# Thirteen warm-up matmuls on the preamble's zeros, and the input's two halves on one DMA queue

## The chip, the cores and the metric

One Trainium2 chip, all 8 of its cores. Each core computes one of the eight sequences of 512 tokens; nothing is exchanged between them. The metric is the device time of one execution in microseconds (us), that of the slowest core. It is given as the median of several runs.

## What is computed

A parallel block on x of shape (8, 512, 128), float32. `_L0_attn_ref` is attention with 16 heads of 8 channels, with a layer norm of its own; `_L0_ffn_ref` is a feed-forward part in the manner of RWKV, which mixes each token with the one before it.

```python
x = L0_attn_z
xn = _layernorm(x, axis=-1)
x = x + _L0_attn_ref(xn, ...) + _L0_ffn_ref(xn, ...)
# attention, in short
zn = layernorm(xn) * ln_w + ln_b
q, k, v = split(zn @ W_qkv + b_qkv)          # 16 heads, 8 channels each
attn = softmax(q @ k.T * 8 ** -0.5)
out = xn + (attn @ v) @ W_proj + b_proj
# feed-forward, in short
xr, xk = mu * x + (1 - mu) * x_prev          # one mu for each
out = sigmoid(xr @ W_r) * (relu(xk @ W_k) ** 2 @ W_v)
```

## The kernel before

It is written engine by engine, with semaphores by hand: each engine's block is a fixed sequence, and `wait_ge` lines are the only thing that orders engines against each other. A core does these stages.

1. **Loads.** SP issues on its queue z's first half (L285, two of the four tiles of 128 tokens), the weights w_q and w_k (L286, 128 KB), the five other weights (L287, 320 KB) and the row constants (L288, 128 KB with their broadcast). ScalarE issues on its own queue z's second half (L343) and the column constants (L345).
2. **Warm-up.** TensorE waits for a tile `warm` that VectorE sets to zero (L673, L509) and multiplies it with itself ten times (`warm_up`, L502 to L505). The results go to a bank that is overwritten later. Float32 matmuls are two instructions each in the trace, each with a weight load of its own; transposes are one. `times` is WARM_UP, a constant at L44.
3. **Statistics.** VectorE computes mean and variance of each tile (L678 to L686), half by half; GpSimd raises the variances to the power -1/2 (L314); VectorE writes the normed tiles zn (L608).
4. **Transposes and projections.** TensorE transposes zn (`turn_zn`, L516), ScalarE copies the halves out with ln_w and ln_b (L352), and TensorE makes the first halves of q and k and the second half of q for the first two head groups (`first_q`, `first_k`, all through L458). VectorE splits k and q in a high and a low float16 part (`k_high`, L622; `q_low`, L614; L626) and shuffles them into stacks (L633).
5. **Values and scores.** TensorE waits for the other weights (L535), makes the values' product (L537, through L462), and then the first scores (L417) and the second half of k.
6. **Attention.** 32 steps: scores for two heads of one key tile (L434), exp on ScalarE (L381), probabilities times values (L452). The jobs of the feed-forward part lie between the steps by the table AFTER_STEP.
7. **End.** Heads are divided by their sums, projected and added; two stores. A last check decides whether an exact version must run, which it doesn't with these inputs.

TensorE's own order around the change is

```python
pe.wait_ge(s_warm_in, 1)
warm_up(WARM_UP)
pe.wait_ge(s_ident, 2)
turn_zn(0); turn_zn(1)
pe.wait_ge(s_w_first, 2)
first_q(0); first_k(0); first_q(1)
pe.wait_ge(s_w, 16)
by_tokens(V_BANK, zn_T, w_v, range(NT), 0).then_inc(s_v_ps, 1)
```

The preamble, ahead of all this, writes a few constants of one element per partition (among them the zeros `const-float32-0.0`), and a barrier of all engines follows it.

Of the kernel before, what the change touches and what calls it, by code (L numbers as in the profile page):

```python
# [13 lines left out]
P = 128  # L14
# [3 lines left out]
NT = T // P  # L18
# [8 lines left out]
PAIR = 2  # L27
# [13 lines left out]
EXP_SCALE = SCALE / GROW ** 2  # L41
SHIFT = 60.0
DEN_MIN, DEN_MAX = 1e-27, 1e28
WARM_UP = 10  # L44
FIRST = 2 * PAIRS


# [14 lines left out]
def build(nc, z, w_all, cols, rows, out):  # L62
    with ExitStack() as ctx:
        def sb(name, shape, dt=F32):
            return ctx.enter_context(nc.sbuf_tensor(name, shape, dt))

        def sem(name):
            return ctx.enter_context(nc.semaphore(name))


        z_sb = sb("z_sb", [P, NT, D])
# [5 lines left out]
        row_sb = sb("row_sb", [P, 2, D])  # L77

        ident = sb("ident", [P, P])
        warm = sb("warm", [P, P])  # L80
        ones = sb("ones", [P, 1])
        minus_half = sb("minus_half", [P, NT])
        one_minus_mu = sb("one_minus_mu", [P, 2])
# [55 lines left out]
        bank = ctx.enter_context(nc.psum_tensor("bank", [P, 8, T], F32))  # L139
        S, J, O = 0, 4, 6  # L140
# [11 lines left out]
        s_z = [sem(f"z_half{i}_loaded") for i in range(2)]  # L152
# [8 lines left out]
        s_bias = sem("bias_of_q_and_mu_steps_done")  # L161
        s_w_first = sem("weights_of_first_pair_done")
        s_w_second = sem("weights_of_second_pair_done")
        s_warm_in = sem("operand_of_warm_up_set")

        s_bn = sem("bn_stats_done")
        s_mv = sem("mean_var_done")
# [65 lines left out]
        def half(i):  # L233
            return slice(i * HT, (i + 1) * HT)
# [4 lines left out]
        def tiles_of(i):  # L239
            return slice(i * HTILES, (i + 1) * HTILES)  # L240
# [4 lines left out]
        def step_banks(s):  # L245


            first = J if s == STEPS - 1 else S + PAIR * (PAIRS - 1 - s % PAIRS)
            return [first + i for i in range(PAIR)]

        def step_done(s):

            return s + 1 + FIRST - PAIRS
# [6 lines left out]
        def first_weights(x):  # L260


            return (w_first[:, x, :].rearrange("p (j r c) -> p j r c", j=GH, r=PARTS),
                    w_sb[:, (W_Q, W_K)[x], :].rearrange("p (j pr c) -> p j pr c", j=GH, pr=NPG)[:, :, 0, :].unsqueeze(2)
                    .to_broadcast([P, GH, PARTS, PAIR_G * DH]))
# [6 lines left out]
        def again_if_needed(eng):  # L272
            eng.wait_ge(s_redo, 1)
            again = eng.alloc_register("again")
            eng.reg_load(again, redo[0:1, 0:1])
            return again
# [4 lines left out]
        @block.sync  # L281
        def _(sp):
            z_tok = z.rearrange("(p t) d -> p t d", t=NT)
            out_tok = out.rearrange("(p t) d -> p t d", t=NT)
            sp.dma_start(z_sb[:, tiles_of(0), :], z_tok[:, tiles_of(0), :]).then_inc(s_z[0], 16)  # L285
            sp.dma_start(w_sb[:, 0:W_V, :], w_all[:, 0:W_V, :]).then_inc(s_w_qk, 16)  # L286
            sp.dma_start(w_sb[:, W_V:, :], w_all[:, W_V:, :]).then_inc(s_w, 16)  # L287
            sp.dma_start(row_sb[:, :, :], rows.partition_broadcast(P)).then_inc(s_rows, 16)  # L288
            for i in range(2):
                sp.wait_ge(s_y, (1, len(Y_PARTS))[i])  # L290
                sp.dma_start(out_tok[:, tiles_of(i), :], y_sb[:, tiles_of(i), :]).then_inc(s_store, 16)
            again = again_if_needed(sp)
            sp.wait_ge(s_store, 32)
            with sp.If_ne(again, 0):
                sp.wait_ge(s_x_y, 1)
                sp.dma_start(out_tok, y_sb[:, :, :]).then_inc(s_store, 16)
                sp.wait_ge(s_store, 48)
# [42 lines left out]

        @block.scalar
        def _(act):
            act.dma_start(z_sb[:, tiles_of(1), :], z.rearrange("(p t) d -> p t d", t=NT)[:, tiles_of(1), :])\  # L343
                .then_inc(s_z[1], 16)
            act.dma_start(col_sb[:, :], cols).then_inc(s_cols, 16)  # L345
            act.wait_ge(s_w_qk, 16)
            for x in range(2):
                nc.scalar.activation(*first_weights(x), ACT.Copy, scale=GROW).then_inc(s_w_first, 1)  # L348
            act.wait_ge(s_cols, 16)
            def zn_turned(i):  # L350
                act.wait_ge(s_zn_ps, i + 1)
                nc.scalar.activation(zn_T[:, half(i)], bank[:, ZN_BANK[i], 0:HT], ACT.Identity, scale=ln_w, bias=ln_b)\  # L352
                    .then_inc(s_zn_T, 1)

            def q_high(i):

                act.wait_ge(s_q_ps, i + 1)
                nc.scalar.activation(q_hi[:, half(i)], bank[:, Q0[i], 0:HT], ACT.Identity, scale=low,  # L358
                                     bias=b_q_low[:, 0:1]).then_inc(s_q_hi0, 1)

            for i in range(2):
                zn_turned(i)
            act.wait_ge(s_bias, 2)
            for i in range(2):
                q_high(i)

            for n in range(FIRST):
                i, pair = divmod(n, PAIRS)
                first = step_banks(pair)[0]
                act.wait_ge(s_scores, n + 1)  # L370
                nc.scalar.activation(probs[:, 0, PAIR * pair:PAIR * (pair + 1), half(i)],  # L371
                                     bank[:, first:first + PAIR, half(i)], ACT.Exp, scale=EXP_SCALE, bias=-SHIFT)\
                    .then_inc(s_probs, 1)
            for s in range(PAIRS, STEPS - PAIRS):
                u, pair = divmod(s, PAIRS)
                heads = slice(PAIR * pair, PAIR * (pair + 1))
                first = step_banks(s)[0]
                if u >= SLOTS:
                    act.wait_ge(s_pv, pv_done(u - SLOTS))
                act.wait_ge(s_scores, step_done(s))  # L380
                nc.scalar.activation(probs[:, u % SLOTS, heads, :], bank[:, first:first + PAIR, :], ACT.Exp,  # L381
                                     scale=EXP_SCALE, bias=-SHIFT).then_inc(s_probs, 1)
                if s == GATE_STEP:
                    act.wait_ge(s_r_ps, 1)
                    nc.scalar.activation(gate[:, :], bank[:, JOB_BANK["ffn_r"], :], ACT.Tanh, scale=0.5)\
                        .then_inc(s_gate, 1)
            u = UNITS - 1
            act.wait_ge(s_pv, pv_done(u - SLOTS))
            act.wait_ge(s_scores, step_done(STEPS - 1))
            for i in range(2):  # L390
                nc.scalar.activation(  # L391
                    probs[:, u % SLOTS, :, half(i)], bank[:, J - PAIR:J + PAIR, half(i)], ACT.Exp, scale=EXP_SCALE,
                    bias=-SHIFT).then_inc(s_probs, 1)

            again = again_if_needed(act)
            with act.If_ne(again, 0):
                for e in range(H):
                    act.wait_ge(s_x_max, 2 * e + 2)
                    for qt in range(NT):
                        nc.scalar.activation(probs[:, 0, qt, :], bank[:, S + qt, :], ACT.Exp, scale=SCALE,  # L400
                                             bias=x_bias[:, qt:qt + 1], accum_out=x_den[:, qt:qt + 1])\
                            .then_inc(s_x_probs, 1)
# [3 lines left out]
        def _(pe):  # L406
# [93 lines left out]
                        mm.then_inc(s_v_ffn, 1)  # L500

            def warm_up(times):  # L502
                for i in range(times):
                    mm = nc.tensor.matmul(bank[:, S + PAIR + i % PAIR, 0:P], warm[:, :], warm[:, :], start=True, stop=True)  # L504
                return mm  # L505


            skips_exact = pe.mark_branch_hint_location()
            pe.wait_ge(s_warm_in, 1)  # L509
            warm_up(WARM_UP)  # L510
            pe.wait_ge(s_ident, 2)

# [52 lines left out]
            with nc.body("pe_exact", valid_engines=[mybir.EngineType.PE]):  # L565
                pe.wait_ge(s_y, len(Y_PARTS))
                for e in range(H):
                    g, j = divmod(e, GH)
                    if j == 0:
                        for x, w in enumerate((W_Q, W_K)):  # L570
                            for i in range(GH):
                                at = GH * DH * i + DH * g
                                mm = nc.tensor.matmul(bank[CW * i:CW * i + DH, J + x, :], w_sb[:, w, at:at + DH], zn_T[:, :],
                                                      start=True, stop=True)
# [5 lines left out]
                    for qt in range(NT):  # L580
                        mm = nc.tensor.matmul(bank[:, S + qt, :], x_q[rows_of, tile(qt)], x_k[rows_of, :], start=True,
                                              stop=True)
                    mm.then_inc(s_x_scores, 1)
                    pe.wait_ge(s_x_probs, NT * (e + 1))
                    for qt in range(NT):
                        for kt in range(NT):
                            mm = nc.tensor.transpose(bank[:, O, tile(kt)], probs[:, 0, qt, tile(kt)], ident[:, :])
                        mm.then_inc(s_x_turned, 1)
                        pe.wait_ge(s_x_copied, NT * e + qt + 1)
                        for kt in range(NT):  # L590
                            mm = nc.tensor.matmul(bank[:, O + 1, qt * DH:(qt + 1) * DH], x_probs_T[:, tile(kt)],
                                                  v_sb[:, kt, e, 0:DH], start=kt == 0, stop=kt == NT - 1)
                        mm.then_inc(s_x_pv, 1)
                pe.wait_ge(s_x_heads, H)
                for t in range(NT):
                    mm = nc.tensor.transpose(bank[:, J, tile(t)], x_msa[:, t, :], ident[:, :])
# [8 lines left out]
        def _(dve):  # L605
# [57 lines left out]
            def heads_normed(g, n, blocks):  # L663
# [5 lines left out]
                nc.vector.tensor_tensor(msa[:, blocks, DH * g:DH * (g + 1)], o_T[:, g % 2, blocks, 0:DH],  # L669
                                        rden.unsqueeze(2).to_broadcast([P, blocks.stop - blocks.start, DH]), ALU.mult)\  # L670
                    .then_inc(s_msa, 1)

            nc.vector.memset(warm[:, :], 0.0).then_inc(s_warm_in, 1)  # L673

            for i in range(2):
                dve.wait_ge(s_z[i], 16)
# [178 lines left out]
```

## Time and profile before

| | |
|---|---|
| time, median of 3 runs | 53.37 us (53.35 to 53.52) |
| the profiled execution's own time | 53.62 us |
| its span on the slowest core (core 0) | 51.8 us |
| spans of the eight cores | 50.0 to 51.8 us |
| busy share of the span on core 0 | TensorE 85%, ScalarE 69%, VectorE 55%, GpSimd 18% |
| chain that ended last, by engine | VectorE 40%, TensorE 24%, ScalarE 17%, issue 7%, DMA 6% |

The span runs from the first to the last instruction of a core; the execution's time is longer by what lies around it. Times in the rows are counted from the span's start. A row of a timeline gives start, duration, engine, line, operation, the tensors written and read, the count, and in brackets how long the engine was idle before and what ended the idling. PE is TensorE, PEld its weight loads, DVE VectorE, ACT ScalarE, POOL GpSimd, SP SyncE; a q behind an engine's name is its sequencer. The granted clock is a share of TensorE's full 2.4 GHz.

### The profile page before, as it was taken

Reading aid. Unit: us, or ns where it says so; the run is one execution under the profiler, and the core shown is the slowest. Engines: PE = TensorE matmul, PEld = TensorE weight load, DVE = VectorE, ACT = ScalarE, POOL = GpSimd, SP = SyncE. Lnnn points to the kernel's source line nnn. Section 1 sums busy time; section 2 is a strip of 40 time slices with the busy share of each in tenths; the row PEclk is TensorE's granted clock in tenths of the full one; section 3 lists DMA queues with packets and bytes.
Section 4 is the critical chain, followed back from the end, with each engine's and each line's share of the span. In section 5 each row is a group of like instructions: output and inputs, shape, how many; then the busy total and the mean of one; then the engine's idle time right before and its main releaser. Section 6 shows DMA issues by size and latency. Waiting matters only on the chain.

```text
span 51.8 us, 861 instructions; the slowest of 8 cores (50.0 to 51.8 us)
## 1 busy us (share of the span) xinstructions
PE 43.8 (85%) x306; PEld 19.7 (38%) x306; DVE 28.5 (55%) x92; ACT 35.6 (69%) x42; POOL 9.6 (18%) x21
## 2 busy tenths in 40 slices
PE   1999589998999878999859999997999889873910
PEld 1999248773422012142041313415151322411600
DVE  1009840299999999898993005900019800059860
ACT  0723053449797999997997789599998999950000
POOL 4951996000004950000000000800000000000000
PEclk9999999999999999999999999999999999999997
DMA  0497200000000000000000000000000000000032
GB/s 0 91 274 190 77 30 0 0 0 0 0 0 6 0 0 13 0 0 0 0 0 0 0 0 0 0 0 0 0 13 6 0 0 0 0 0 0 0 125 77
DMA packets 1156, 1.17 MB, mean 23 GB/s; under 512 B 256, under 2 KB 1024, under 8 KB 1152
## 3 DMA queue, kind: packets, MB, share of 16 engines
q1 hardware_dynamic: 864, 0.98, 7.2%
q10 hardware_dynamic: 288, 0.14, 1.2%
q8 instruction: 2, 0.03, 0.2%
q14 instruction: 2, 0.02, 0.1%
HBM read 0.86 MB, written 0.26 MB: 22 GB/s over the span
## 4 chain that ended last, share of the span: by engine, by line
DVE 40%; PE 24%; ACT 17%; issue 7%; DMA 6%; POOL 1%; DVEq 0%; ACTq 0%; POOLq 0%
ACT probs L381 16%; PE bank L452 9%; DMA z_sb<-z 6%; DVE rows_qk L639 5%; PE bank L458 4%; PE bank L462 4%; PE bank L434 3%; DVE mixed L739 3%; DVE q_st L652 3%; PE bank L491 2%; DVE k_st L655 2%; DVE q_hi L649 2%; DVE k_hi L622 2%; DVE k_st L633 2%; DVE xn L608 2%
## 5 line engine op out<-in xcount | busy, mean ns | idle before, releaser
L381 ACT ACTIVATE probs<-bank 128x1024 f32<-128x1024 f32 x28 | 27.0, 1026 | 2.3 <-PE bank L434 1.9
L452 PE MATMUL bank<-probs,v_sb 128*32 128x512 f32 (+1 forms) x160 | 17.2, 517 | 0.5 <-ACT probs L391 0.3
L434 PE MATMUL bank<-q_st,k_st 32*128 32x512 f16 x60 | 10.6, 385 | 1.2 <-ACT probs L381 1.0
L434 PEld LDWEIGHTS bank<-q_st,k_st 32*128 32x128 f16 x60 | 2.6, 91 | 14.8 <-ACT probs L381 9.3
L452 PEld LDWEIGHTS bank<-probs,v_sb 128*32 128x32 f32 x160 | 3.5, 108 | 5.4 <-issue 2.7
L504 PE MATMUL bank<-warm 128*128 128x128 f32 x20 | 4.6, 429 | 1.0 <-DVE warm L673 1.0
L504 PEld LDWEIGHTS bank<-warm 128*128 128x128 f32 x20 | 4.3, 331 | 1.0 <-DVE warm L673 1.0
L458 PE MATMUL bank<-zn_T,w_first 128*128 128x256 f32 x8 | 3.5, 584 | 0.2 <-ACT zn_T L352 0.2
L338 POOL TENSOR_TENSOR k_act<-k_relu 128x512 f32<-128x512 f32 x1 | 1.0, 1041 | 13.6 <-DVE k_relu L743 13.6
L748 DVE SCALAR_TENSOR_TENSOR ffn<-gate,bank 128x512 f32<-128x512 f32 x1 | 0.7, 687 | 5.0 <-PE bank L462 5.0
L758 DVE STREAM_TRANSPOSE o_T<-bank 128x256 f32<-128x256 f32 x2 | 0.9, 450 | 4.6 <-PE bank L452 4.6
L743 DVE TENSOR_SCALAR k_relu<-bank 128x512 f32<-128x512 f32 x1 | 0.7, 692 | 4.1 <-PE bank L491 4.1
L622 DVE TENSOR_SCALAR k_hi<-bank,col_sb 128x128 f16<-128x128 f32 (+1 forms) x3 | 1.2, 390 | 2.9 <-PE bank L458 2.9
L333 POOL TENSOR_TENSOR y_part<-z_sb,xn 128x512 f32<-128x512 f32 x1 | 1.3, 1283 | 7.7 <-DVE xn L608 7.7
L639 DVE STREAM_SHUFFLE rows_qk<-bank 128x512 int32<-128x512 int32 x4 | 2.7, 732 | 0.0
L678 DVE BATCH_NORM_STATS2 bn<-z_sb 128x6 f32<-128x128 f32 x4 | 1.0, 282 | 3.0 <-DMA z_sb<-z 3.0
L352 ACT ACTIVATE zn_T<-bank,col_sb 128x256 f32<-128x256 f32 x2 | 1.1, 564 | 2.1 <-PE bank L516 2.1
L371 ACT ACTIVATE probs<-bank 128x512 f32<-128x512 f32 x4 | 2.1, 594 | 0.6 <-PE bank L417 0.6
L458 PEld LDWEIGHTS bank<-zn_T,w_first 128*128 128x128 f32 x8 | 2.1, 292 | 0.9 <-issue 0.4
L348 ACT ACT_TABLE_LOAD x1 | 1.3, 1283 | 1.6 <-PEq L848 1.6
L358 ACT ACTIVATE q_hi<-bank,b_q_low,col_sb 128x256 f16<-128x256 f32 x2 | 1.1, 564 | 1.8 <-PE bank L458 1.8
L462 PE MATMUL bank<-w_sb,msa_T 128*128 128x128 f32 x8 | 1.4, 300 | 1.0 <-DVE msa_T L763 0.9
(71 smaller groups left out, 52.1 us busy)
## 6 DMA issues: line engine op xcount, KB each, us to landing
w_sb<-w_all SPq DMA_DIRECT2D x1, 320.0 KB, 4.8
out<-y_sb SPq DMA_DIRECT2D x2, 128.0 KB, 1.7
z_sb<-z ACTq DMA_DIRECT2D x1, 128.0 KB, 3.4
z_sb<-z SPq DMA_DIRECT2D x1, 128.0 KB, 3.2
w_sb<-w_all SPq DMA_DIRECT2D x1, 128.0 KB, 3.3
row_sb<-rows SPq DMA_DIRECT2D x1, 128.0 KB, 5.6
col_sb<-cols ACTq DMA_DIRECT2D x1, 5.5 KB, 3.4
```

Of the source, the lines that this page charges most:

```text
L333: nc.gpsimd.tensor_tensor(y_part[:, :, :], z_sb[:, :, :], xn[:, :, :], ALU.add).then_inc(s_base, 1)
L371: nc.scalar.activation(probs[:, 0, PAIR * pair:PAIR * (pair + 1), half(i)], bank[:, first:first + PAIR, half(i)], ACT.Exp, scale=EXP_SCALE ...
L381: nc.scalar.activation(probs[:, u % SLOTS, heads, :], bank[:, first:first + PAIR, :], ACT.Exp, scale=EXP_SCALE, bias=-SHIFT).then_inc(s_pr ...
L434: mm = nc.tensor.matmul(bank[:, at, :], k_st[own, g, tile(kt)], q_st[own, g, :], start=True, stop=True)
L452: mm = nc.tensor.matmul(bank[CW * j:CW * (j + 1), at, 0:tokens.stop - tokens.start], v_sb[:, kt, GH * g + j, :], probs[:, u % SLOTS, j, to ...
L458: return nc.tensor.matmul(bank[:, at, to], w, zn_T[:, half(i)], start=True, stop=True)
L462: mm = nc.tensor.matmul(bank[:, at, tile(to0 + n)], of[:, tile(t)], w, start=True, stop=True)
L504: mm = nc.tensor.matmul(bank[:, S + PAIR + i % PAIR, 0:P], warm[:, :], warm[:, :], start=True, stop=True)
L622: nc.vector.tensor_scalar(k_hi[:, a:b], k_keys(a, b), low, None, ALU.mult).then_inc(s_k_hi, 1)
L639: nc.vector.stream_shuffle(rows_qk[:, g2, x, :].bitcast(I32), bank[:, JOB_BANK["qk"], :].bitcast(I32), rows_from).then_inc(s_qk_rows, 1)
L652: nc.vector.scalar_tensor_tensor(q_st[:, g, :], q_rows, bias, q_hi[:, :], ALU.add, ALU.subtract)\
L739: nc.vector.scalar_tensor_tensor(mixed[:, i, :], xn_T[:, P:P + T], col_sb[:, C_MU + i:C_MU + i + 1], mix_t[:, i, :], ALU.mult, ALU.add).th ...
```

## The change

The warm-up reads the preamble's zeros, broadcast from one element per partition, in the place of a tile of its own, so that tile, VectorE's memset, the semaphore and the wait are gone. There are 13 warm-up matmuls. z's second half moves from ScalarE's queue to SP's, behind the first half; w_q and w_k follow it; SP then waits until the second half has landed before it issues the other weights and the row constants.

```diff
-WARM_UP = 10
+WARM_UP = 13
...
-        warm = sb("warm", [P, P])
...
-        s_warm_in = sem("operand_of_warm_up_set")
...
-            sp.dma_start(z_sb[:, tiles_of(0), :], z_tok[:, tiles_of(0), :]).then_inc(s_z[0], 16)
+            for i in range(2):
+                sp.dma_start(z_sb[:, tiles_of(i), :], z_tok[:, tiles_of(i), :]).then_inc(s_z[i], 16)
             sp.dma_start(w_sb[:, 0:W_V, :], w_all[:, 0:W_V, :]).then_inc(s_w_qk, 16)
+            sp.wait_ge(s_z[1], 16)
             sp.dma_start(w_sb[:, W_V:, :], w_all[:, W_V:, :]).then_inc(s_w, 16)
             sp.dma_start(row_sb[:, :, :], rows.partition_broadcast(P)).then_inc(s_rows, 16)
...
-            act.dma_start(z_sb[:, tiles_of(1), :], z.rearrange("(p t) d -> p t d", t=NT)[:, tiles_of(1), :])\
-                .then_inc(s_z[1], 16)
             act.dma_start(col_sb[:, :], cols).then_inc(s_cols, 16)
...
             def warm_up(times):
+                zeros = nc.const_aps.tensor(0.0, [P, P])
                 for i in range(times):
-                    mm = nc.tensor.matmul(bank[:, S + PAIR + i % PAIR, 0:P], warm[:, :], warm[:, :], start=True, stop=True)
-                return mm
+                    nc.tensor.matmul(bank[:, S + PAIR + i % PAIR, 0:P], zeros, zeros, start=True, stop=True)
...
-            pe.wait_ge(s_warm_in, 1)
             warm_up(WARM_UP)
             pe.wait_ge(s_ident, 2)
...
-            nc.vector.memset(warm[:, :], 0.0).then_inc(s_warm_in, 1)
```

SP's own order at its start, with what each instruction waits for, before:

```order
L281 UNCONDITIONAL_BRANCH [waits barrier_Pool_Activation_PE_DVE_SP_release]
L285 DMA z_sb<-z 128x256
L286 DMA w_sb<-w_all 128x256
L287 DMA w_sb<-w_all 128x640
L288 DMA row_sb<-rows 128x256
```

and with the change:

```order
L279 UNCONDITIONAL_BRANCH [waits barrier_Pool_Activation_PE_DVE_SP_release]
L284 DMA z_sb<-z 128x256 x2
L285 DMA w_sb<-w_all 128x256
L287 DMA w_sb<-w_all 128x640 [waits z_half1_loaded]
L288 DMA row_sb<-rows 128x256
```

z's second half has moved in front of w_q and w_k, and the two last loads stand behind a wait for it. TensorE's order from its start to the values' product, before:

```order
L508 BRANCH_PREFETCH_HINT
L504 MATMUL bank<-warm 128x128 [waits operand_of_warm_up_set]
L504 MATMUL bank<-warm 128x128 x9
L516 MATMUL bank<-ident,zn 128x128 [waits zn_tiles_done,ident_steps_done]
L516 MATMUL bank<-ident,zn 128x128 [waits zn_tiles_done] x3
L458 MATMUL bank<-zn_T,w_first 128x256 [waits zn_T_halves_done,weights_of_first_pair_done]
L458 MATMUL bank<-zn_T,w_first 128x256 [waits zn_T_halves_done] x2
L462 MATMUL bank<-w_sb,zn_T 128x128 [waits other_weights_loaded]
```

and with the change:

```order
L506 BRANCH_PREFETCH_HINT
L503 MATMUL bank<-const-float32-0.0 128x128 x13
L513 MATMUL bank<-ident,zn 128x128 [waits zn_tiles_done,ident_steps_done]
L513 MATMUL bank<-ident,zn 128x128 [waits zn_tiles_done] x3
L456 MATMUL bank<-zn_T,w_first 128x256 [waits zn_T_halves_done,weights_of_first_pair_done]
L456 MATMUL bank<-zn_T,w_first 128x256 [waits zn_T_halves_done] x2
L460 MATMUL bank<-w_sb,zn_T 128x128 [waits other_weights_loaded]
```

The first matmul has lost its wait and three have been added; what follows is the same, two or three lines higher in the file.

## Rows read from the trace of the kernel before

**Rows 1.** Span and mean granted clock of each core.

```profile
core 0: 51.8 us, clock 0.995
core 1: 50.7 us, clock 1.000
core 2: 51.8 us, clock 0.967
```

**Rows 2.** Chain that ended last on core 0: start us, us, what.

```profile
0.73 3.22 DMA z_sb<-z
...
3.97 0.49 DVE bn L678 x2
...
6.32 0.67 PE bank L516 x2
...
7.80 2.06 PE bank L458 x4
...
9.98 0.35 DVE k_hi L622
```

**Rows 3.** Timeline of core 1, from warm-up to values' product.

```profile
1.04 4.64 PE L504 MATMUL bank<-warm 128*128 128x128 f32 x20 [1.04 <-DVE warm L673]
...
6.32 1.21 PE L516 MATMUL bank<-ident,zn 128*128 128x128 f32 x4 [0.64 <-DVE zn L608]
...
7.62 1.53 PE L458 MATMUL bank<-zn_T,w_first 128*128 128x256 f32 x6
...
8.87 0.35 DVE L622 TENSOR_SCALAR k_hi<-bank,col_sb 128x128 f16<-128x128 f32 x1 [1.73 <-PE bank L458]
8.99 1.05 PE L462 MATMUL bank<-w_sb,zn_T 128*128 128x128 f32 x8
```

**Rows 4.** Timelines of core 2 (four rows) and core 3 (three).

```profile
1.04 3.93 PE L504 MATMUL bank<-warm 128*128 128x128 f32 x20 [1.04 <-DVE warm L673]
...
6.23 1.21 PE L516 MATMUL bank<-ident,zn 128*128 128x128 f32 x4 [1.25 <-DVE zn L608]
...
7.53 2.90 PE L458 MATMUL bank<-zn_T,w_first 128*128 128x256 f32 x6
...
9.72 0.35 DVE L622 TENSOR_SCALAR k_hi<-bank,col_sb 128x128 f16<-128x128 f32 x1 [2.67 <-PE bank L458]
...
1.04 4.18 PE L504 MATMUL bank<-warm 128*128 128x128 f32 x20 [1.04 <-DVE warm L673]
...
6.02 1.17 PE L516 MATMUL bank<-ident,zn 128*128 128x128 f32 x4 [0.80 <-DVE zn L608]
...
7.33 1.53 PE L458 MATMUL bank<-zn_T,w_first 128*128 128x256 f32 x6
```

**Rows 5.** Core 2, stretch 8 to 9 us: busy times, granted clock, DMA share, GB/s.

```profile
8.00:9.00 1.00, 1.00 (x4) 0.73 (x3) 0.00 (x0) 0.22 (x2) 0.50 (x3) 0.50 0.00 0
```

**Rows 6.** Core 0: VectorE's rows in the timeline, and durations of the warm-up's instructions.

```profile
0.82 0.17 DVE L673 MEMSET warm<- 128x128 f32 x1 [0.82 <-PEq L848]
...
4.79 0.48 DVE L678 BATCH_NORM_STATS2 bn<-z_sb 128x6 f32<-128x128 f32 x2
...
L504 PE MATMUL bank<-warm x20: 421/421/579, 1.0 to 5.3; 128*128 128x128 f32 x20
```

**Rows 7.** Core 0's issue of L287; DMA issues (KB, us to landing): core 0, last row core 7.

```profile
1.64 0.42 SPq L287 DMA_DIRECT2D w_sb<-w_all  x1
...
w_sb<-w_all SPq DMA_DIRECT2D x1, 320.0 KB, 4.8
out<-y_sb SPq DMA_DIRECT2D x2, 128.0 KB, 1.7
z_sb<-z ACTq DMA_DIRECT2D x1, 128.0 KB, 3.4
...
w_sb<-w_all SPq DMA_DIRECT2D x1, 128.0 KB, 3.3
...
w_sb<-w_all SPq DMA_DIRECT2D x1, 320.0 KB, 6.3
```

## The prediction

> **What bounds the kernel now.** I read the spans of the eight cores first [rows 1]. The time is that of the slowest core, and the cores fall into two kinds: 0 and 2 end at 51.8 us, core 1 at 50.7. They run the same program, so whatever parts them is worth about 1.1 us to the metric, and a fix counts only if it helps every core of the slow kind.
>
> The chain of waits of core 0 [rows 2] tells where to look. It starts with 3.22 us of z's first half, goes through VectorE's statistics from 3.97, reaches TensorE's transposes of zn at 6.32 and its first three projections at 7.80, and gives VectorE its first k product at 9.98 (the instruction that writes k_hi). From there VectorE is the chain up to 26 us. I take the start of that k_hi as a milestone: what follows it takes 51.8 - 9.98 = 41.8 us on core 0 and 50.7 - 8.87 = 41.8 us on core 1 [rows 1 to 3]. So nearly the whole difference arises before the milestone, and so does everything this change touches.
>
> The timelines of cores 1, 2 and 3 [rows 3, 4] show where. On core 1 the transposes start at 6.32, as on core 0, and the milestone comes 2.55 us later; on core 0 it comes 3.66 us later, on core 2 3.49 us. The granted clock in [rows 5] explains core 2: 0.50 (the 1.2 GHz level) from 8 to 9 us, where core 1's mean over its whole span is 1.000 (2.4 GHz) [rows 1]. On core 0 the records never show the lower level there, but its projections tell the same: the four matmuls ahead of the milestone fill 2.06 us of its chain, where all six of core 1's are done in 1.53 [rows 2, 3].
>
> What did TensorE do before? There are two ways into the slow kind. On core 2 the ten warm-up matmuls (20 instructions) ran partly fast, 3.93 us against 4.64 on core 1. They ended early, TensorE then sat idle for 1.25 us until zn came, and the clock fell under the projections, 2.90 us instead of 1.53. Core 3 ran its warm-up partly fast too (4.18), idled 0.80 us and kept the clock: 1.53 [rows 4]. On core 0 all 20 ran at one slow pace, with a median of 421 and a minimum of 421 ns [rows 6], and the fast clock came only after the projections; core 1, with the same times up to its transposes, got it before them. The engine's clock moves at moments that differ from core to core, and with ten matmuls some core of eight ends badly.
>
> **The change part by part.**
>
> *Start of the warm-up.* Now it waits for VectorE's memset: 0.82 + 0.17, start at 1.04 [rows 6]. Without the wait the first matmul can start when TensorE leaves the same barrier. No row shows that moment; VectorE leaves it at 0.82, and 1.04 is the other end. I take 0.85, nearest to VectorE's row: 0.19 earlier, with 0 to 0.22 as bounds. The memset itself is worth nothing to VectorE, which then idles until z comes at about 4 us.
>
> *Three more matmuls.* They are six instructions. At the slow pace one takes (4.64 - 0.42) / 19 = 0.22 us, the 0.42 being the duration of one [rows 3, 6]: +1.33 us. At the fast pace I take half, +0.67. On a core like 2, which reached the fast pace already, the warm-up ends at 4.97 + 0.67 - 0.10 (half of the earlier start) = 5.5, so the idle before the transposes at 6.2 is 0.7 us, under the 0.80 that core 3 survived. On a core like 0 or 1 it ends at 5.68 + 1.33 - 0.19 = 6.82, and the next instruction can start 0.20 before that (0.42 long at a pace of 0.22): 6.62. That is later than the 6.32 at which zn was ready, so here the warm-up becomes what the transposes wait for, by 0.3 us. It is the price of this edit. In return TensorE is busy without a break from 0.85 to the end of the transposes, so that core 0's kind should have the fast clock by its projections.
>
> *The operand.* The preamble's zeros are one element per partition, read over and over. The trace has no such matmul. The nearest row is that of the old warm-up, the same number of columns and the same type, and by it I take no difference; the bound above is a load and a matmul that no longer overlap, a rival below. A gain has no row for it and I take none.
>
> *z on one queue.* z's first half is alone in front now, and its second half follows on the same queue instead of coming beside it on ScalarE's. The first half took 3.22 us from issue, the second 3.4 [rows 2, 7]. The second is issued some 0.45 us later (SP's issues are 0.45 us apart: two of them lie between 0.73 and 1.64 [rows 2, 7], so its second comes at 1.18), so it lands at 4.1 to 4.6; VectorE starts on it at 4.79 [rows 6]. It is hidden unless the first half gains more than 0.3. Whether the first half lands earlier is open: between 0 and 1.5 us (a lone transfer of its size, the store of the output, took 1.7). I take 0.4, nearer to the lower end, since a load at the kernel's start is the row that resembles it. On the cores whose transposes now wait for the warm-up this gains nothing; on the others it shortens the chain. ScalarE's queue keeps only the column constants, and its table load comes 0.4 us earlier, into idle time.
>
> *w_q and w_k* are issued at 1.64 instead of 1.18. They landed at 1.18 + 3.3 = 4.5, and the projections that use them start at 7.80, with two short copies between, so even 1 us more is hidden.
>
> *The new wait on SP.* The other weights (320 KB) and the row constants now are issued when z's second half is in, at about 4.1, which was 1.64 for the weights [rows 7]. Nothing else stands behind that wait but the stores at the end. The 320 KB took 4.8 us from issue on core 0 and 6.3 on core 7, the longest of the eight [rows 7], with the earlier loads in front. With nothing in front I add the 1.7 us of the lone store and the time from w_q's landing to this landing, 1.64 + 4.8 - 4.5 = 1.9 us on core 0: 3.6 us, a landing at 7.7. The bounds are 5.8 (the store's 1.7 from 4.1) and 10.4 (4.1 + 6.3). TensorE wants them after its third projection: 8.99 on core 1 [rows 3], 9.2 to 9.3 if the transposes start at 6.62. So up to 9.2 they cost nothing. The Trainium skill (DMA: Bandwidth & Descriptors, Anatomy of one DMA) puts a transfer at about 2.0 us fixed and the bytes at 436 GB/s, a fit for another issuing path; as an estimate that is 2.8 us here and a landing at 6.9, by which this wait could never cost anything. The trace does not bear that figure out for these loads: this one took 4.8 us on core 0, with others in front. The row constants follow behind; VectorE adds them to the values' product, which comes after that, so they have as much time again.
>
> *The sum.* The slowest core afterwards is one whose whole warm-up is slow. Transposes at 6.62; if its clock rises before them the milestone is 2.55 later, at 9.17, and if it rises during them they take core 0's 1.48 and then core 1's 1.25, 9.35. With 41.8 behind it the span is 51.0 to 51.15. Against 51.8 the gain is 0.75 us (0.65 to 0.8). The profiled execution took 53.62 us, 1.8 around its span; 53.62 - 0.75 = 52.87. The median shown is 53.37, 0.25 below the profiled one, so I forecast **52.6 us** for the median.
>
> **The rivals.**
>
> *A. As summed* (0.73): 52.6. With all warm-ups turning fast early and z earlier the slowest span is core 1's without the last 0.4, some 50.3, and the time 51.9.
>
> *B. Some core still loses the clock* (0.12). For it: between 8 cores and moments that nobody chooses, the margin of core 2's kind is thin (0.7 against 0.80 us of idle). Against it: with z earlier the idle shrinks. The milestone is then 3.4 to 3.7 after transposes at 5.9 to 6.2, 9.3 to 9.9, plus up to 0.3 afterwards; with 41.8, the 1.8 and less the 0.25 that is 52.7 to 53.5, 53.1 in the middle. The Trainium skill (TensorE: Matmul & The Clock Gate, Part 4: PE-mode transpose) says that transposes don't count as busy for the clock; by that rule the idle stretch reaches to the first projection, on core 2's kind still 2.0 us, and a core falls more easily: 53.1. The trace leaves it open: core 3 got from the end of its warm-up to the projections in 2.1 us (5.22 to 7.33) and kept its clock, core 2 took 2.6 and lost it.
>
> *C. The other weights come too late* (0.06), the rival on the slower side. TensorE stands in front of the values' product from 9.0, the scores behind it are delayed, and so is ScalarE. Its price is the landing less 9.2. Up to 9.9 it only eats the gain; beyond, the time is over today's. With the upper bound, 10.4, the span is 51.0 + 1.2 = 52.2, the time 53.8.
>
> *D. Zeros read from one element are slower* (0.05). The warm-up's end moves by 26 times the difference. From 6.62, the transposes may start 0.75 us later before the gain is gone: 0.25 for 0.22 us each. If load and matmul stop overlapping (0.33 us) the transposes start at 9.5: 55.5 us.
>
> *E. No net effect* (0.04): the two halves of [rows 4]'s story balance and the time stays at 53.3.
>
> **How the numbers follow.** A change of 0.3% (0.16 us) is about what a measurement of this kernel can tell from none. Faster: A and most of B, a third of C: 0.84. Same: E and some of B: 0.07. Slower: D, most of C: 0.09. The range takes A from its early end up to most of B, 51.9 to 53.3, leaving C, D and the rest outside.
>
> **What would show it.** In the profile afterwards: the first warm-up matmul at 0.82 to 0.9; 26 warm-up instructions, ending at 6.8 on slow-paced cores; transposes there at about 6.6 with no idle before them; the first six projections taking 1.53 on every core and the granted clock at 1.00 from 7 to 11 us; spans of the eight cores within 1 us, none over 51.3. z's first statistics earlier than 3.97. The values' product not waiting for the weights. I am wrong if a core still shows 0.50 under its projections, if one warm-up instruction takes over 0.42 us, or if TensorE waits for a DMA near 9 us.

## The result, and the profile after

The changed kernel takes 52.78 us (median of 4, 52.61 to 52.86) against 53.45 (median of 4, 53.35 to 53.55), a ratio of 0.987 with a 95% interval of 0.984 to 0.991. The profiled execution took 52.76 us. A ratio leaves out executions more than 1.5% above a kernel's fastest, but the times told below include them, since here most of them come from the kernel itself.

The spans of the eight cores after (us, mean granted clock) answer to [rows 1]:

```profile
core 0: 50.4 us, clock 0.996
core 1: 50.0 us, clock 0.992
core 2: 51.0 us, clock 1.000
core 3: 50.1 us, clock 0.993
core 4: 51.0 us, clock 1.000
core 5: 50.4 us, clock 0.997
core 6: 50.7 us, clock 0.999
core 7: 50.4 us, clock 0.996
```

The two slowest are at 51.0 where they were at 51.8, and the reader should see that they are now the ones with clock 1.000. That figure is no sign of speed. Core 2 is recorded at a granted clock of 1.00 from 1 to 6 us, while its warm-up matmuls run at the slow pace throughout. The durations tell. The timeline of core 2 answers to [rows 3, 4]. Two rows of core 2 before come first, to compare z's landing and the scaling of w_q and w_k with:

```profile
3.92 0.49 DVE L678 BATCH_NORM_STATS2 bn<-z_sb 128x6 f32<-128x128 f32 x2 [2.93 <-DMA z_sb<-z]
...
4.47 0.51 ACT L348 ACTIVATE w_first<-w_sb 128x128 f32<-128x128 f32 x2 [1.54 <-DMA w_sb<-w_all]
```

and after:

```profile
0.72 0.86 SPq L284 DMA_DIRECT2D z_sb<-z  x2
0.96 5.91 PE L503 MATMUL bank<-const-float32-0.0 128*128 128x128 f32 x26 [0.96 <-PEq L843]
...
1.63 0.42 SPq L285 DMA_DIRECT2D w_sb<-w_all  x1
3.20 0.49 DVE L673 BATCH_NORM_STATS2 bn<-z_sb 128x6 f32<-128x128 f32 x2 [3.20 <-DMA z_sb<-z]
...
4.08 0.33 SPq L287 DMA_DIRECT2D w_sb<-w_all  x1
...
5.01 0.60 DVE L605 TENSOR_SCALAR zn<-z_sb,mean_var,rstd 128x128 f32<-128x128 f32 x2
5.51 0.51 ACT L346 ACTIVATE w_first<-w_sb 128x128 f32<-128x128 f32 x2 [3.08 <-DMA w_sb<-w_all]
...
6.66 0.69 PE L513 MATMUL bank<-ident,zn 128*128 128x128 f32 x4
...
7.94 1.53 PE L456 MATMUL bank<-zn_T,w_first 128*128 128x256 f32 x6 [0.59 <-ACT zn_T L350]
...
9.19 0.35 DVE L619 TENSOR_SCALAR k_hi<-bank,col_sb 128x128 f16<-128x128 f32 x1 [2.77 <-PE bank L456]
9.31 1.05 PE L460 MATMUL bank<-w_sb,zn_T 128*128 128x128 f32 x8
```

and the durations of its warm-up instructions (minimum, median, maximum in ns) to [rows 6]:

```profile
L503 PE MATMUL bank<-const-float32-0.0 x26: 421/421/576, 1.0 to 6.4; 128*128 128x128 f32 x26
```

None of the 26 runs faster than 421 ns, so this is the wholly slow kind. The transposes follow without a break at 6.66 and the projections take 1.53 us, the fast kind's time, where core 2 had 2.90 before [rows 4]. All eight cores now have 1.53. The milestone, the first k_hi, is at 9.19; the slow kind had 9.72 and 9.98. But the first zn was ready long before. VectorE began it at 5.01, and on core 0 before, a start of zn at 5.83 let the transposes start 0.49 later, at 6.32. So here they could have started at 5.5 and waited 1.16 us for the warm-up. All eight cores wait in this way: each starts its transposes as its warm-up ends, from 5.83 to 6.66, and by the same reckoning the wait is 0.60 us (core 1) to 1.41 us (core 4, whose zn began at 4.75).

The loads of core 2 answer to [rows 7] (KB, us to landing):

```profile
w_sb<-w_all SPq DMA_DIRECT2D x1, 320.0 KB, 3.5
z_sb<-z SPq DMA_DIRECT2D x2, 128.0 KB, 2.7
out<-y_sb SPq DMA_DIRECT2D x2, 128.0 KB, 1.7
w_sb<-w_all SPq DMA_DIRECT2D x1, 128.0 KB, 3.9
```

z's statistics start at 3.20 instead of 3.92, the other weights land at 4.08 + 3.5 = 7.6, and TensorE asks for them at 9.31.

### The profile page after: what moved, and what is told of

Same layout as the page of the kernel before. It is cut to its first block, busy times and chain, and to the rows that moved or that the text cites. A ratio compares the mean times of both kernels' runs of the same rounds, so it can differ in the third digit from the quotient of the medians.

```text
span 51.0 us, 872 instructions; the slowest of 8 cores (50.0 to 51.0 us)
## 1 busy us (share of the span) xinstructions
PE 42.9 (84%) x312; PEld 19.8 (39%) x312; DVE 28.3 (56%) x91; ACT 35.4 (70%) x42; POOL 9.6 (19%) x21
## 3 DMA queue, kind: packets, MB, share of 16 engines
q1 hardware_dynamic: 1008, 1.11, 9.0%
## 4 chain that ended last, share of the span: by engine, by line
PE 43%; DVE 38%; ACT 9%; issue 6%; DVEq 0%; ACTq 0%
PE bank L450 13%; PE bank L503 12%; ACT probs L379 7%; PE bank L432 6%; PE bank L460 6%; DVE rows_qk L636 5%; DVE mixed L734 3%; DVE q_st L649 3%; PE bank L489 2%; DVE k_st L652 2%; PE bank L456 2%; DVE q_hi L646 2%; DVE k_hi L619 2%; DVE k_st L630 2%; DVE xn L605 2%
## 5 line engine op out<-in xcount | busy, mean ns | idle before, releaser
L503 PE MATMUL bank<-const-float32-0.0 128*128 128x128 f32 x26 | 5.9, 427 | 1.0 <-PEq L843 1.0
L503 PEld LDWEIGHTS bank<-const-float32-0.0 128*128 128x128 f32 x26 | 5.6, 331 | 0.9 <-issue 0.9
L456 PE MATMUL bank<-zn_T,w_first 128*128 128x256 f32 x8 | 2.2, 401 | 0.6 <-ACT zn_T L350 0.6
L346 ACT ACTIVATE w_first<-w_sb 128x128 f32<-128x128 f32 x2 | 0.5, 300 | 3.1 <-DMA w_sb<-w_all 3.1
L656 DVE STREAM_TRANSPOSE o_T<-bank 128x512 f32<-128x512 f32 x3 | 2.1, 707 | 0.0
L460 PE MATMUL bank<-w_sb,mixed 128*128 128x128 f32 x8 | 1.4, 300 | 0.7 <-DVE mixed L734 0.7
(70 smaller groups left out, 50.5 us busy)
```

Source lines behind the costliest of these rows:

```text
L456: return nc.tensor.matmul(bank[:, at, to], w, zn_T[:, half(i)], start=True, stop=True)
L460: mm = nc.tensor.matmul(bank[:, at, tile(to0 + n)], of[:, tile(t)], w, start=True, stop=True)
L503: nc.tensor.matmul(bank[:, S + PAIR + i % PAIR, 0:P], zeros, zeros, start=True, stop=True)
L656: nc.vector.transpose(o_T[:, g % 2, :, :].rearrange("p b c -> p (b c)"), bank[:, O + g % 2, :])\
```

## The experiments

The time could have come from three things: the earlier z, the longer warm-up, and the weights held back. (The removed wait for the memset comes with the warm-up; it is worth 0.08 us at its start.) The first four kernels take the change apart and move the number of warm-up matmuls. Kernels of one group ran on the same chip. In the first group the kernel before took 53.82 us (median of 11).

### The loads alone

The kernel before, ten matmuls on its own tile and with its wait, with

```diff
-            sp.dma_start(z_sb[:, tiles_of(0), :], ...).then_inc(s_z[0], 16)
+            for i in range(2):
+                sp.dma_start(z_sb[:, tiles_of(i), :], ...).then_inc(s_z[i], 16)
             sp.dma_start(w_sb[:, 0:W_V, :], ...).then_inc(s_w_qk, 16)
+            sp.wait_ge(s_z[1], 16)
...
-            act.dma_start(z_sb[:, tiles_of(1), :], ...).then_inc(s_z[1], 16)
```

> The kernel before with the new order of loads alone: ten warm-up matmuls on their own tile, with the wait. Theory 1 (the clock is what parts the cores, and after the change the slowest core is set by the end of its warm-up): z lands at about 3.0 as in the profile after, the transposes start at 5.5 to 5.7. Whatever core then ran a wholly slow warm-up gets a late clock: milestone (first k_hi) 3.4 to 3.7 after the transposes on at least one core, that is at about 9.2, span 51.0, ratio to before 0.985. Theory 2 (z's earlier landing alone is the gain, the clock no matter): all cores take 2.55 from transposes to milestone, the slowest span is 50.2 or less, ratio 0.97. Theory 3 (z's landing gains nothing): ratio 1.00.

Measured: three executions at 52.41 to 52.44, and three at 53.45, 53.46 and 53.80; the ratio of the first three is 0.976 (0.970 to 0.982). The profiled one is of the second sort. Seven cores have spans of 49.7 to 50.1 us; core 6 has 51.7, and this is its timeline:

```profile
1.04 4.63 PE L504 MATMUL bank<-warm 128*128 128x128 f32 x20 [1.04 <-DVE warm L673]
3.44 0.49 DVE L678 BATCH_NORM_STATS2 bn<-z_sb 128x6 f32<-128x128 f32 x2 [2.46 <-DMA z_sb<-z]
4.66 0.48 DVE L678 BATCH_NORM_STATS2 bn<-z_sb 128x6 f32<-128x128 f32 x2 [0.31 <-DMA z_sb<-z]
...
6.03 0.66 PE L516 MATMUL bank<-ident,zn 128*128 128x128 f32 x2 [0.36 <-DVE zn L608]
...
6.88 0.73 PE L516 MATMUL bank<-ident,zn 128*128 128x128 f32 x2 [0.19 <-DVE zn L608]
7.50 2.90 PE L458 MATMUL bank<-zn_T,w_first 128*128 128x256 f32 x6
...
9.69 0.35 DVE L622 TENSOR_SCALAR k_hi<-bank,col_sb 128x128 f16<-128x128 f32 x1 [2.61 <-PE bank L458]
```

A single core whose warm-up was wholly slow, with small gaps after it (z came late there, its second half too), kept the slow clock under its projections: 2.90 for 1.53, milestone at 9.69, 3.66 after the transposes. Cores 0, 1 and 5 had the same slow warm-up and transposes at 5.46 to 5.55 and got the fast clock. In the other two executions above 53.4, which were not profiled, one or two cores stand out, with spans of 51.2 to 52.0 among others of 49.8 to 50.4. So with the new loads alone half of the executions have no late core, and these take 52.4; in the other half the late core stays and takes the gain away. Theory 1's "at least one core" in every execution was too much: it was so in half of them. Theory 2 gives the good half and can't explain the rest; theory 3 falls.

### The warm-up alone

The kernel after with the old order of loads (the same edit backwards).

> The kernel after with the old order of loads: 13 matmuls on the preamble's zeros without the wait, z's second half on ScalarE's queue, no wait on SP. Theory 1: transposes on wholly slow cores at 6.66 as after, milestone 9.2, slowest span 51.0 and ratio to before 0.987, the same as the whole change; no core shows the lower clock under its projections. Theory 2: zn is ready at 5.7 to 6.3 as before, so the loads' gain is missing and the ratio is 1.00.

Measured: 52.88 us (52.66 to 53.31), ratio 0.986 (0.980 to 0.991), as theory 1 had it, and against theory 2. All cores have 1.53 for the projections. Three of them (0, 3 and 6) are early ones, which ended the warm-up before zn and idled 0.25 to 0.55 us; core 6 ended it at 5.53, where the prediction had 5.5 for this kind. In the profiled execution (53.31) the slowest core, 7 with 51.5 us, waited for z instead of the warm-up:

```profile
0.96 5.90 PE L503 MATMUL bank<-const-float32-0.0 128*128 128x128 f32 x26 [0.96 <-PEq L843]
...
4.90 0.49 DVE L673 BATCH_NORM_STATS2 bn<-z_sb 128x6 f32<-128x128 f32 x2 [4.90 <-DMA z_sb<-z]
...
7.21 1.21 PE L513 MATMUL bank<-ident,zn 128*128 128x128 f32 x4 [0.35 <-DVE zn L605]
8.51 1.53 PE L456 MATMUL bank<-zn_T,w_first 128*128 128x256 f32 x6
```

The warm-up part alone gives the whole gain of the change, 0.986 against 0.987. The loads alone give more, but only in half of the executions. The two meet at the same point, the start of the transposes, and the later of the two sets it.

### Ten and sixteen matmuls

The kernel after with another constant:

```diff
-WARM_UP = 13
+WARM_UP = 10
```

> The kernel after with 10 warm-up matmuls instead of 13. Theory 1: the transposes start 6 x 0.21 = 1.3 us earlier on slow-paced cores (5.5, where z allows it), but the fast clock comes too late on some core, whose milestone is 3.4 to 3.7 after them: 9.1, span 50.9, ratio to before 0.985, no better than 13. Theory 4 (after the change the warm-up is simply too long, and the clock needs no more than z's early landing gives it): span 50.0, ratio 0.97.

Ten, measured: 52.37, 52.40, 52.42 and 52.51, and 53.85 and 53.93; ratio of the first four 0.976 (0.971 to 0.981). In the two high ones a single core has a span of 52.0 or 52.1 and all others 50.5 or less. Theory 1 foresaw the late core, but not that executions without one would be 0.3 us quicker than with 13. These fit theory 4, which can't explain the high ones.

Sixteen, by the same edit:

> The kernel after with 16 warm-up matmuls instead of 13. Theory 1: a wholly slow warm-up can't last so long, since the fast clock comes inside it; a core whose clock rises at about 6.9 finishes the last ones at the fast pace, so the slowest milestone moves by less than 6 x 0.21 = 1.3 us, by 0.6 to 1.0: span 51.6 to 52.0, ratio to before 1.000 to 1.008. Theory 2 or a hidden warm-up: no change against 13, ratio 0.987.

Measured: 53.58 us (53.36 to 53.65), ratio 0.997 (0.993 to 1.002), slowest span 51.7, with the transposes at 7.46 on that core. Theory 1's range was 51.6 to 52.0; its ratio, 1.000 to 1.008, was a little high. The fast clock came inside this warm-up, as it said: the instructions of that core read

```profile
L503 PE MATMUL bank<-const-float32-0.0 x32: 273/421/572, 1.0 to 7.3; 128*128 128x128 f32 x32
```

with a minimum of 273 ns, where core 2 with 13 has 421. Six more instructions put off the start of the transposes by 0.80 us instead of the 1.3 of the slow pace, and the time rose by as much, from 52.8 to 53.6. Whoever had gone from the kernel before straight to sixteen would have found no clear change.

### Eleven, twelve, and thirteen again

The same edit, on another chip, where the kernel before took 53.97 us (median of 11).

> The kernel after with 11 warm-up matmuls instead of 13. What 10 and 13 showed: with 13 every core waits for the warm-up's end (slow pace, 6.66), with 10 the best executions are quicker (52.4) but some core now and then gets its clock too late (53.9). Theory 1: the wholly slow warm-up ends 4 x 0.21 = 0.85 us earlier than with 13, transposes at 5.8, and the late core becomes rarer than with 10 (2 of 6 executions). Most executions at 52.4 to 52.5, none or one of six above 53.3. Theory 5 (the 53.9 of ten matmuls came from outside the kernel): as many high executions with 11 as with 10, and with 12 and 13 too.

Eleven: 52.09 to 52.41 in five executions, 53.46 in one; median 52.19.

> The kernel after with 12 warm-up matmuls. Theory 1: transposes on wholly slow cores at 6.24, milestone 8.8, span 50.6, time 52.4 to 52.5, no execution above 53.2. Theory 5: some high executions as with 10.

Twelve: 52.32 to 52.56 in all six; median 52.46. The slowest span is 50.7, where theory 1 had 50.6.

> The kernel after, unchanged, on the same chip as its neighbours. Theory 1: 52.6 to 52.9 in every execution, the slowest core one whose transposes start at 6.66. Theory 5: some executions 1 us or more above the rest.

Thirteen: 52.55 to 52.91 in all six; median 52.66. In the profile, cores 2 and 4 (51.0 and 51.1 us) had a wholly slow warm-up, with transposes at 6.66 and 6.65; core 1 (51.0) started them at 6.08 and then waited for something else, on which more below. All projections take 1.53. Theory 5, by which the high executions come from outside, does not fit: on this one chip 10 of 11 executions of the kernel before took 53.48 us or more, and none of the 12 with twelve or thirteen matmuls more than 52.91.

### No wait on SP

```diff
-            sp.wait_ge(s_z[1], 16)
```

> The kernel after without SP's wait for z's second half; all loads are issued back to back from 0.72. Theory 6 (holding the other weights back is what makes z land at 3.0 instead of 3.9): z's first statistics at 3.6 or later on the median core, the same time within 0.3% since the warm-up still sets the slowest core unless z comes after 4.3. Theory 7 (z's halves on one queue, ahead of the rest, are enough): first statistics stay at 2.9 to 3.4, time the same as with the wait.

Measured on the same chip: 52.67 us (52.56 to 52.88), against 52.66 with the wait. z's first statistics start at 2.85 to 3.70 on the eight cores, 2.93 to 3.25 with the wait. So the order on one queue is what brings z in early, and the wait adds nothing that the time shows. Nor is the 3.70, on core 2, a sign that the wait narrows z's spread: the kernel without a warm-up, below, has the wait and also a core at 3.70. Theory 7 fits, and theory 6 falls.

One difference stays open. Without the wait ScalarE scaled w_q and w_k at 4.87 to 5.35, with it at 5.48 to 6.85 in the profile on this chip, but at 4.54 to 5.92 in that with twelve matmuls. One profile of each can't tell whether the wait delays these weights; with 13 matmuls it would be hidden, with fewer it might not, and that wasn't tried.

### No warm-up, and ten to twelve counted again

A third chip, where the kernel before took 53.71 us (median of 29; five of them at 52.2 to 52.7 and all others from 53.2 up). First `WARM_UP = 0`:

> The kernel after with no warm-up matmul at all. Theory 1 (the clock is what the warm-up buys): no core has the fast clock at its projections; transposes at 5.3 to 5.7 as z allows, milestone 3.4 to 3.7 later on all eight, and the slow clock goes on behind the milestone, so that the span is 1.3 us or more over that of 10 to 12 matmuls: 51.5 to 52.5, time 53.2 to 54.3. Theory 2 (z's landing is all): 52.0 or less, under every kernel so far.

Measured: 53.78 us (53.68 to 53.94, four executions), the usual time of the kernel before. All eight cores have 2.72 to 2.90 for the projections. The timeline of core 0, the slowest with 52.0 us:

```profile
5.72 1.35 PE L513 MATMUL bank<-ident,zn 128*128 128x128 f32 x4 [5.72 <-DVE zn L605]
...
7.19 2.90 PE L456 MATMUL bank<-zn_T,w_first 128*128 128x256 f32 x6
...
9.38 0.35 DVE L619 TENSOR_SCALAR k_hi<-bank,col_sb 128x128 f16<-128x128 f32 x1 [2.84 <-PE bank L456]
```

The milestone comes 3.66 us after the transposes, exactly core 0's 3.66 before [rows 2], and 42.6 us follow instead of 41.8. This is the price of the clock alone: 1.1 us up to the milestone and 0.8 behind it. z's earlier landing brings the milestone from core 0's 9.98 to 9.38, and the slow clock behind it takes the gain back. So theory 2 falls.

Then the counts:

> Ten warm-up matmuls again, to count. Theory 1: two kinds of execution as before, most at 52.3 to 52.5 and some (one to four of six) at 53.4 to 54, in which one core lost its clock under the projections.

> Eleven again, to count. Theory 1: most at 52.1 to 52.3, at most two of six above 53.3.

> Twelve again, to count. Theory 1: all six within 52.3 to 52.6 and none above 53.2; 0.2 us below 13 matmuls, whose wholly slow warm-up ends 0.42 us later.

| warm-up matmuls (new loads) | executions | high ones | the others |
|---|---|---|---|
| 10 | 6 + 12 | 4 (53.20, 53.74, 53.85, 53.93) | 51.80 to 52.51 |
| 11 | 6 + 12 | 1 (53.46) | 52.02 to 52.41 |
| 12 | 6 + 12 | none | 52.17 to 52.79 |
| 13 | 4 + 6 | none | 52.55 to 52.91 |
| 16 | 6 | none | 53.36 to 53.65 |

With the repeats' medians, 52.07 for ten, 52.17 for eleven and 52.50 for twelve, the picture holds. The expectation that all executions of twelve lie within 52.3 to 52.6 was a little narrow. Ten is the quickest in its usual execution. On this chip eleven is the quickest on average, 52.16 against 52.28 for ten and 52.46 for twelve, and its one high time came on another chip. Twelve is the one to take if high ones must be rare; none in 18 doesn't show that there are none at all. No high execution with ten or eleven was profiled; their spans show one late core each, at 51.4 to 52.1 with all others at 50.7 or less. Eleven and twelve both beat the kernel after, by 0.2 to 0.5 us, side by side on one chip: 52.19 and 52.46 against 52.66.

The kernel before shows what the change is really worth. Of its 55 executions in all groups, 49 took 53.25 us or more, and six 52.2 to 52.7. In the three groups here every one of the long ones has a core with a span of 51.5 or more, and none of the six has one over 50.9. Against its five short ones on this chip, the usual executions with new loads have ratios of 0.995 (0.992 to 0.999) with ten matmuls, 0.997 (0.993 to 1.001) with eleven and 1.001 (0.996 to 1.006) with twelve. So an execution without a late core is hardly quicker than it was, and with 13 matmuls (52.55 to 52.91) it is no quicker at all. The gain is that the late core, present in nine of ten executions of the kernel before, is gone.

Why doesn't ten gain its full 1.3 us on 13? Another wait takes over, which the long warm-up had hidden. On core 3 of the first profile with ten (the slowest, 50.6 us):

```profile
5.76 1.35 PE L513 MATMUL bank<-ident,zn 128*128 128x128 f32 x4 [0.17 <-DVE zn L605]
6.50 0.51 ACT L346 ACTIVATE w_first<-w_sb 128x128 f32<-128x128 f32 x2 [4.07 <-DMA w_sb<-w_all]
6.92 1.00 ACT L350 ACTIVATE zn_T<-bank,col_sb 128x256 f32<-128x256 f32 x2
7.61 1.53 PE L456 MATMUL bank<-zn_T,w_first 128*128 128x256 f32 x6 [0.50 <-ACT zn_T L350]
```

ScalarE scales w_q and w_k before it copies the transposed zn, and they landed only at 6.5. Here the projections start 1.85 us after the transposes instead of 1.30 [rows 3]. Core 1 of the repeat with 13 has the same, 1.88 us (6.08 to 7.96):

```profile
6.08 0.60 PE L513 MATMUL bank<-ident,zn 128*128 128x128 f32 x4
6.85 0.51 ACT L346 ACTIVATE w_first<-w_sb 128x128 f32<-128x128 f32 x2 [4.42 <-DMA w_sb<-w_all]
...
7.96 1.53 PE L456 MATMUL bank<-zn_T,w_first 128*128 128x256 f32 x6 [1.28 <-ACT zn_T L350]
```

This is a cost of the new loads: with the old ones and 13 matmuls the scaling starts at 3.92 to 4.50 on seven cores and at 5.28 on the eighth. Getting them earlier by another queue, or putting zn's copy ahead of them, wasn't tried.

## Why the prediction came out right, and where it didn't

The chain of causes held. Cores differ by when TensorE gets its fast clock; the longer warm-up puts every core's projections on it; the slowest core becomes one with a wholly slow warm-up. The times along this chain came within a tenth: end of the warm-up 6.82 forecast and 6.87 measured, transposes 6.62 and 6.66, milestone 9.17 and 9.19, span 51.0 to 51.15 and 51.0. Several terms were off, small against the whole, and partly against each other. One piece of luck was in the base: the executions behind the 53.37 all had late cores. Six of 55 don't, and against those the kernel after gains nothing.

- *Start of the warm-up.* 0.85 taken, 0.96 measured: the removed wait gave 0.08 us and not 0.19. The bounds held it, but the sign named for it, a first matmul at 0.82 to 0.9, missed.
- *The operand.* No difference taken, none measured: a median and a minimum of 421 ns for both. The sign "over 0.42 us" was badly worded, since one instruction of 26 took 576 ns, as one of 20 took up to 579 before [rows 6]. Rival D is out.
- *z on one queue.* 0.4 us taken for the first half, 0.7 measured on core 2 (3.92 to 3.20), and 0.4 to 1.1 over the eight cores. The mechanism was left open and the size too small on five of the eight. The warning that the second half is hidden only up to 0.3 us of gain was right in kind: on a few cores VectorE waits for it, as the 0.31 us on core 6 above. The Trainium skill (DMA: Bandwidth & Descriptors, Issuing engines are not separate DMA queues) has transfers from both queues interleave on the same engines, with only issue time saved by a second queue. The halves on core 2 agree: side by side they took 3.2 and 3.4 us, and one behind the other the first is in 0.7 us earlier while the second lands at 4.1 as before.
- *w_q and w_k.* The step failed in its size. Their issue is 0.45 us later, but ScalarE scaled them 1.04 us later on core 2 in the profile after (5.51 for 4.47), 0.45 to 1.66 us later over the eight cores, and 2.2 us later on core 1 of the repeat (6.85 for 4.61). The prediction said that 1 us more is hidden; that core was past it, and its milestone, 9.20, is level with those of the wholly slow cores 2 and 4 there, 9.23 and 9.31. With ten matmuls it is the wait of the slowest core, as shown.
- *The other weights.* A landing at 7.7 taken, 7.6 measured; they were asked for at 9.31. Rival C was out of reach. The estimate from the Trainium skill's figure was 2.8 us from issue; this trace has 3.5.
- *From the profile to the median.* The forecast took the 0.25 us off by which the median before lay under the profiled execution. More executions put the kernel before at 53.45, and after the change the profiled one, 52.76, lies at the median, 52.78. Without that subtraction the forecast would have been 52.87, and 52.6 was low by 0.18. It was one execution's excess taken for a constant.
- *The clock's signs.* The reading of core 1's mean clock, 1.000, as 2.4 GHz throughout was unsafe, as was the sign of a granted clock of 1.00 from 7 to 11 us: core 0 before has 1.00 there, too, under slow projections.

Rival B did not occur in 10 executions of 13 matmuls, nor in the 12 with the old loads or without SP's wait. Whether transposes count as busy stays open. Cores 2 and 4 before idled 1.25 and 1.11 us ahead of the transposes, had 2.56 and 2.42 us from the warm-up's end to the projections, and lost the clock. Core 3 before, with 0.80 and 2.1, kept it, and so did core 2 of the repeat with ten, with 0.79 and 2.1 (4.97 to 7.07). Both measures part the cores alike, and no core here has one of them long and the other short.

What the prediction missed is the other side of the edit. It saw the transposes wait for the warm-up on wholly slow cores by 0.3 us. With z earlier than it took, they wait on all eight, by up to 1.41 us, and the early kind, for which it had 0.7 us of idle, no longer idles. It costed the longer warm-up with z where it was.

## What to carry to other kernels

A warm-up has two costs, being too short on the unluckiest core and being too long on all. Its right length is set by when the real work is ready, so when a load gets faster, tune the length again: here 11 or 12 and not 13. Judge such an edit by many executions and all cores, since a rare late core shows neither in one profile nor in a median, and a common one can be all that the edit removes. When two edits move the same start, the later of the two sets it, and their gains don't add.

## What the runs showed of the hardware that was not expected

- The mean granted clock misleads here. In the profile after, the cores with 1.000 were the ones whose warm-up was slowest. A core that is slow from the start to the end of its first projections (core 0 before, or all of them without a warm-up) is recorded at 0.99 to 1.00. Only the durations show it: at least 421 ns for a warm-up matmul that takes 273 at the fast clock, and 2.90 us for the six projections that take 1.53 there.
- On one chip the kernel before with ten matmuls and the new kernel with none have the same medians, 53.7 and 53.8 us: one late core in eight costs about as much as eight. What the old loads without a warm-up would take wasn't run.
- The moment at which the clock rises differs from core to core within one execution: the 26 warm-up instructions took from 5.05 us (core 1) to 5.91 (core 2) in the profile after.
